# Degree products of a GRU message-passing kernel in three row groups, with n and z kept in PSUM

## The edit

- The degree rows and the bias weights are held three times, at partitions 0, 32 and 64 (`degl` by three loads of 6 rows in place of two of 3 rows; `WB` set up on 70 rows). The product for psR reads the first copy, that for psI the second, that for psZ the third.
- In `gates` the product into psN now comes ahead of the three degree products.
- tanh writes n into psI, in place of the SBUF tile `rn`; the sigmoid of z writes into psZ, in place of `zz`. VectorE's h - n, z * d and n + d read them there. So psI's first product waits for `updated` of the round before (before: `npre_done`), and psZ's for `zd_done` (before: `z_ready`); `sigmoid_r` waits for `tanh_done` (before: `updated`).
- In the first pass (the code's t = 0) the degree multiplication `times_deg` reads psD in place of the SBUF copy hT, and `turn_dst` waits for it.

The hunks left out hold the same set-up of `WB`, `bm_rep` and `sel` on 70 rows in place of 6.

```diff
@@ -17,6 +17,8 @@
 AHEAD = 5
 MORE = 3
 FIRST = 1
+GROUPS = 3
+BR = (GROUPS - 1) * 32 + 6
 SKIP = float(1 << 20)
 EPS = 1e-5
 ROUND = float(3 << 22)
@@ -93,17 +95,16 @@
         dhT = [sb(f"dhT{k}", [P, SLOTS]) for k in range(2)]
         hT = [sb(f"hT{k}", [P, SLOTS]) for k in range(2)]
         rn = sb("rn", [P, SLOTS])
-        zz = sb("zz", [P, SLOTS])
         dd = sb("dd", [P, SLOTS])
         same = [sb(f"same{k}", [P, SLOTS], BF16) for k in range(2)]
-        degl = [sb(f"degl{k}", [6, SLOTS], BF16) for k in range(3)]
+        degl = [sb(f"degl{k}", [GROUPS * 32, SLOTS], BF16) for k in range(3)]
         deg_rep = [sb(f"deg_rep{k}", [P, SLOTS], U16) for k in range(2)]
         rows = [sb(f"rows{k}", [P, SLOTS]) for k in range(2)]
         lnbuf = [sb(f"lnbuf{k}", [P, SUB, P]) for k in range(LN_RING)]
         WA = [sb(f"WA{t}", [P, 3 * P]) for t in range(2)]
         WD = [sb(f"WD{t}", [P, 3 * P]) for t in range(2)]
         WH = [sb(f"WH{t}", [P, 3 * P]) for t in range(2)]
-        WB = [sb(f"WB{t}", [6, 3 * P], BF16) for t in range(2)]
+        WB = [sb(f"WB{t}", [BR, 3 * P], BF16) for t in range(2)]
         bias = [sb(f"bias{t}", [P, 4]) for t in range(2)]
         idw = sb("idw", [P, 2 * P])
         ident = idw[:, 1:P + 1]
@@ -259,6 +260,9 @@
         def tcol(t):
             return slice(t * P, (t + 1) * P)
 
+        def group(i):
+            return slice(32 * i, 32 * i + 6)
+
         def sub_rows(ap, s):
             a = s * P * SUB
             return ap[a:min(N, a + P * SUB), :].rearrange("(p r) f -> p r f", r=SUB)
@@ -317,9 +321,10 @@
                 b, d = g % NB, g % 3
                 if g >= 3:
                     sp.wait_ge(z_done, g - 2)
-                for r in (1, 2):
-                    sp.dma_start(degl[d][3 * (r - 1):3 * r, :],
-                                 rows_d[r:r + 1, cols(b)].broadcast_to([3, SLOTS])).then_inc(degl_in[d], 16)
+                for i in range(GROUPS):
+                    sp.dma_start(degl[d][32 * i:32 * i + 6, :],
+                                 bass.AP(rows_d.tensor, EP + b * SLOTS, [[EP, 2], [0, 3], [1, SLOTS]]))\
+                      .then_inc(degl_in[d], 16)
 
             def deg_load(g):
                 b, k = g % NB, g % 2
@@ -563,6 +568,7 @@
                 pe.wait_ge(dst_in[k], (b // RING + 1) * 16 * TILES)
                 if b >= 1:
                     pe.wait_ge(hT_ready, b)
+                    pe.wait_ge(scanned, b)
                 for t in range(TILES):
                     last = nc.tensor.transpose(psD[:, tcol(t)], dstbuf[k][:, tcol(t)], ident)
                 last.then_inc(dst_turned, 1)
@@ -583,19 +589,19 @@
                 nc.tensor.matmul(psR[:, :], WA[t][:, r_], aT[v][:, :], start=False, stop=False)
                 pe.wait_ge(scanned, g + 1)
                 nc.tensor.matmul(psR[:, :], WD[t][:, r_], dhT[v][:, :], start=False, stop=False)
-                pe.wait_ge(degl_in[d], (g // 3 + 1) * 32)
-                if b == 0:
-                    pe.wait_ge(w_ready, t + 1)
-                nc.tensor.matmul(psR[:, :], WB[t][:, r_], degl[d][:, :], start=False, stop=True).then_inc(r_done, 1)
-                if g >= 1:
-                    pe.wait_ge(npre_done, g)
-                nc.tensor.matmul(psI[:, :], WB[t][:, n_], degl[d][:, :], start=True, stop=False)
-                if g >= 1:
-                    pe.wait_ge(z_ready, g)
-                nc.tensor.matmul(psZ[:, :], WB[t][:, z_], degl[d][:, :], start=True, stop=False)
                 if g >= 1:
                     pe.wait_ge(rh_done, g)
                 nc.tensor.matmul(psN[:, :], WH[t][:, 2 * P:3 * P], h, start=True, stop=True).then_inc(n_done, 1)
+                pe.wait_ge(degl_in[d], (g // 3 + 1) * 16 * GROUPS)
+                if b == 0:
+                    pe.wait_ge(w_ready, t + 1)
+                nc.tensor.matmul(psR[:, :], WB[t][group(0), r_], degl[d][group(0), :], start=False, stop=True).then_inc(r_done, 1)
+                if g >= 1:
+                    pe.wait_ge(updated, g)
+                nc.tensor.matmul(psI[:, :], WB[t][group(1), n_], degl[d][group(1), :], start=True, stop=False)
+                if g >= 1:
+                    pe.wait_ge(zd_done, g)
+                nc.tensor.matmul(psZ[:, :], WB[t][group(2), z_], degl[d][group(2), :], start=True, stop=False)
                 nc.tensor.matmul(psI[:, :], WA[t][:, n_], aT[v][:, :], start=False, stop=False)
                 nc.tensor.matmul(psI[:, :], WD[t][:, n_], dhT[v][:, :], start=False, stop=True).then_inc(i_done, 1)
                 if t == 1 and b >= 1:
@@ -741,20 +747,18 @@
             def sigmoid_r(g):
                 act.wait_ge(r_done, g + 1)
                 if g >= 1:
-                    act.wait_ge(updated, g)
+                    act.wait_ge(tanh_done, g)
                 nc.scalar.activation(rn[:, :], psR[:, :], ACT.Sigmoid, bias=bias[g // NB][:, 0:1])\
                   .then_inc(r_ready, 1)
 
             def sigmoid_z(g):
                 act.wait_ge(z_done, g + 1)
-                if g >= 1:
-                    act.wait_ge(zd_done, g)
-                nc.scalar.activation(zz[:, :], psZ[:, :], ACT.Sigmoid, bias=bias[g // NB][:, 1:2])\
+                nc.scalar.activation(psZ[:, :], psZ[:, :], ACT.Sigmoid, bias=bias[g // NB][:, 1:2])\
                   .then_inc(z_ready, 1)
 
             def tanh(g):
                 act.wait_ge(npre_done, g + 1)
-                nc.scalar.activation(rn[:, :], rn[:, :], ACT.Tanh, bias=bias[g // NB][:, 2:3]).then_inc(tanh_done, 1)
+                nc.scalar.activation(psI[:, :], rn[:, :], ACT.Tanh, bias=bias[g // NB][:, 2:3]).then_inc(tanh_done, 1)
 
             def evac_rows(b):
                 act.wait_ge(back_done, b + 1)
...
@@ -986,7 +994,9 @@
                     dve.wait_ge(hT_ready, b + 1)
                 else:
                     dve.wait_ge(updated, b + 1)
-                nc.vector.tensor_tensor(dhT[v][:, :], deg_rep[v][:, :], hT[v][:, :] if t == 0 else h1[:, cols(b)],
+                if g >= 2:
+                    dve.wait_ge(z_done, g - 1)
+                nc.vector.tensor_tensor(dhT[v][:, :], deg_rep[v][:, :], psD[:, :] if t == 0 else h1[:, cols(b)],
                                         ALU.mult).then_inc(scanned, 1)
 
             def reset_h(g):
@@ -1005,18 +1015,18 @@
                 dve.wait_ge(tanh_done, g + 1)
                 if t == 0:
                     dve.wait_ge(hT_ready, b + 1)
-                nc.vector.tensor_tensor(dd[:, :], hT[g % 2][:, :] if t == 0 else h1[:, cols(b)], rn[:, :],
+                nc.vector.tensor_tensor(dd[:, :], hT[g % 2][:, :] if t == 0 else h1[:, cols(b)], psI[:, :],
                                         ALU.subtract).then_inc(diff_done, 1)
 
             def update(g):
                 t, b = divmod(g, NB)
                 dve.wait_ge(z_ready, g + 1)
                 dve.wait_ge(diff_done, g + 1)
-                nc.vector.tensor_tensor(dd[:, :], zz[:, :], dd[:, :], ALU.mult).then_inc(zd_done, 1)
+                nc.vector.tensor_tensor(dd[:, :], psZ[:, :], dd[:, :], ALU.mult).then_inc(zd_done, 1)
                 dve.wait_ge(zd_done, g + 1)
                 if t == 1:
                     dve.wait_ge(back_done, g - 1)
-                nc.vector.tensor_tensor(h1[:, cols(b)] if t == 0 else hT[g % 2][:, :], rn[:, :], dd[:, :],
+                nc.vector.tensor_tensor(h1[:, cols(b)] if t == 0 else hT[g % 2][:, :], psI[:, :], dd[:, :],
                                         ALU.add).then_inc(updated, 1)
 
             def root_step(S, T, c, scale, eps):
```

More of the change, by code:

```diff
@@ L156, in build @@
         wihT = [over_h1(2 * 3 * P).rearrange("p (c g) -> p c g", c=2) for _ in range(2)]
-        bm_rep = [over_h1(2 * 6).rearrange("p (c r) -> p c r", c=2) for _ in range(2)]
+        bm_rep = [over_h1(2 * BR).rearrange("p (c r) -> p c r", c=2) for _ in range(2)]
         bias_f = over_h1(3 * P)
@@ L519, in mult_bias @@
                 for c in range(2):
-                    last = nc.tensor.matmul(to[0:6, 0:3 * P], bm_rep[t][:, c, :], wihT[t][:, c, :],
+                    last = nc.tensor.matmul(to[0:BR, 0:3 * P], bm_rep[t][:, c, :], wihT[t][:, c, :],
                                             start=(c == 0), stop=(c == 1))
@@ L864, in _ @@
             nc.vector.memset(carry[0:1, 0:1], 0.0)
+            nc.vector.memset(sel[0:BR, :], 0.0)
             for a in (f_src, f_dst, near[:, 1, :]):
@@ L904, in _ @@
                     last = nc.vector.tensor_copy(bm_rep[t][:, c, :],
-                                                 bcol[:, 2 * t + c:2 * t + c + 1].broadcast_to([P, 6]))
+                                                 bcol[:, 2 * t + c:2 * t + c + 1].broadcast_to([P, BR]))
             last.then_inc(bm_ready, 1)
@@ L940, in _ @@
             dve.wait_ge(consts, 2)
-            link(nc.vector.tensor_tensor(sel[0:6, 0:3], ident[0:6, 0:3], ident[0:6, 3:6], ALU.add))
+            for i in range(GROUPS):
+                one = ident[group(i), 32 * i:32 * i + 6]
```

(14 more changed lines are left out.)

## The computation

```python
for t in range(2):                       # W_msg (2, 256, 256), W_ih (2, 384, 256), W_hh (2, 384, 128)
    m_in = jnp.concatenate([h[src], h[dst]], axis=-1)
    m = m_in @ W_msg[t].T + b_msg[t]
    agg = jax.ops.segment_sum(m, dst, num_segments=n_nodes)
    gi = agg @ W_ih[t].T + b_ih[t]
    gh = h @ W_hh[t].T + b_hh[t]
    ir, iz, inn = (gi[:, :hd], gi[:, hd:2 * hd], gi[:, 2 * hd:])
    hr, hz, hn = (gh[:, :hd], gh[:, hd:2 * hd], gh[:, 2 * hd:])
    r = jax.nn.sigmoid(ir + hr)
    z = jax.nn.sigmoid(iz + hz)
    n = jnp.tanh(inn + r * hn)
    h_new = (1.0 - z) * n + z * h
    h = jnp.where(has_msg, h_new, h)     # deg > 0
x = _layernorm(x + h)                    # x (100000, 128) f32, 25000 edges sorted by dst, hd = 128
```

## Baseline

| | before |
|---|---|
| median of 3 runs | 1113.23 us |
| the profiled execution, its own time | 1111.45 us |
| its span | 1109.7 us |
| TensorE matmul busy | 1037.3 us (93%) |
| VectorE busy | 866.7 us (78%) |
| ScalarE busy | 763.0 us (69%) |
| GpSimd busy | 790.9 us (71%) |
| granted TensorE clock, mean | 0.974 |
| degree products, 98 of each: psR, psI, psZ | 37.9, 36.9, 37.1 us |
| TensorE, psZ's degree product waiting for the sigmoid of z | 10.7 us in 14 waits |

### One profiled run, no edit

The page is one execution under the profiler, slowest core; times in us unless marked ns, Lnnn a source line. Parts: engine busy times, 40 slices in busy tenths (PEclk is TensorE's granted clock), DMA queues, the critical chain, the costliest instruction groups (busy, mean ns, idle before and its releaser), DMA issues.

```text
span 1109.7 us, 15479 instructions
## 1 busy us (share of the span) xinstructions
PE 1037.3 (93%) x3895; PEld 503.4 (45%) x3895; DVE 866.7 (78%) x2172; ACT 763.0 (69%) x1904; POOL 790.9 (71%) x791
## 2 busy tenths in 40 slices
PE   4899999999999999999959899999999999999990
PEld 2444454445454454544424444444544454454440
DVE  4889988888878888788847887777877877878862
ACT  1396887999988999889957765555556555554331
POOL 6777777777777777775027377777777777777775
PEclk9899999999999999999979999999999999999995
DMA  6799899999999999999867544344334434333310
GB/s 208 240 313 362 286 311 340 314 375 347 318 341 320 362 348 337 323 331 349 294 225 226 168 125 114 115 128 120 116 119 122 116 118 126 117 112 100 104 53 30
DMA packets 125229, 246.04 MB, mean 222 GB/s; under 512 B 25742, under 2 KB 62521, under 8 KB 125140
## 3 DMA queue, kind: packets, MB, share of 16 engines
q1 hardware_dynamic: 96820, 193.47, 50.7%
q0 software_dynamic: 25088, 49.87, 15.3%
q10 hardware_dynamic: 3232, 1.72, 0.6%
HBM read 143.64 MB, written 102.88 MB: 222 GB/s over the span
## 4 chain that ended last, share of the span: by engine, by line
PE 50%; ACT 20%; DVE 18%; issue 7%; DMA 3%; POOL 1%; SPq 1%; ACTq 0%; DVEq 0%; POOLq 0%
ACT lnbuf L771 11%; PE psN L598 5%; DVE st L881 4%; PE psI L599 4%; PE psI L600 4%; PE psR L581 4%; PE psR L583 4%; PE psZ L603 4%; PE psR L585 4%; PE psZ L605 4%; PE psZ L604 4%; PE psV L633 2%; PE psS L558 2%; ACT psV L793 2%; PE psH L619 2%
## 5 line engine op out<-in xcount | busy, mean ns | idle before, releaser
L771 ACT ACTIVATE lnbuf<-lnbuf,small 128x128 f32<-128x128 f32 (+1 forms) x784 | 321.7, 488 | 13.8 <-DVE small L1038 13.7
L445 POOL DMA_INDIRECT srcbuf<-h_rows,pos x196 | 193.1, 985 | 113.2 <-DMA h_rows<-rows 53.7
L477 POOL DMA_INDIRECT out_rows<-h,idx x196 | 201.1, 1026 | 75.6 <-issue 52.5
L445 POOL DMA_INDIRECT dstbuf<-in_x,idx x192 | 194.8, 1015 | 58.5 <-issue 57.0
L445 POOL DMA_INDIRECT srcbuf<-in_x,idx x192 | 192.5, 1003 | 60.0 <-issue 57.0
L757 ACT ACTIVATE rn<-rn,bias 128x512 f32<-128x512 f32 x98 | 70.7, 722 | 127.6 <-DVE rn L1001 127.2
L881 DVE BATCH_NORM_STATS2 st<-lnbuf 128x6 f32<-128x256 f32 x392 | 148.1, 419 | 1.9 <-DMA lnbuf<-in_x 1.8
L745 ACT ACTIVATE rn<-psR,bias 128x512 f32<-128x512 f32 x98 | 66.7, 681 | 93.4 <-PE psR L589 78.1
L977 DVE TENSOR_TENSOR_SCAN aT<-same,aT,psS 128x512 f32<-128x512 bf16 x96 | 122.1, 1272 | 1.8 <-PE psS L558 1.8
L752 ACT ACTIVATE zz<-psZ,bias 128x512 f32<-128x512 f32 x98 | 66.5, 679 | 69.1 <-PE psZ L605 69.1
L1015 DVE TENSOR_TENSOR dd<-zz,dd 128x512 f32<-128x512 f32 x98 | 67.4, 688 | 55.0 <-ACT zz L752 54.9
(11 more groups left out here) (189 smaller groups left out, 1827.2 us busy)
## 6 DMA issues: line engine op xcount, KB each, us to landing
lnbuf<-in_x SPq DMA_DIRECT2D x97, 512.0 KB, 7.4
out_rows<-lnbuf SPq DMA_DIRECT2D x97, 512.0 KB, 6.6
same<-rows_d SPq DMA_DIRECT2D x98, 128.0 KB
deg_rep<-deg_d SPq DMA_DIRECT2D x98, 128.0 KB
h_rows<-srcbuf SPq DMA_DIRECT2D x49, 256.0 KB
xd_spill<-dstbuf SPq DMA_DIRECT2D x49, 256.0 KB, 5.2
h_rows<-rows SPq DMA_DIRECT2D x49, 256.0 KB
dstbuf<-xd_spill SPq DMA_DIRECT2D x49, 256.0 KB, 2.7
```

The costliest lines, as they stand in the source:

```text
L445: nc.gpsimd.indirect_dma_start(out=buf[:, tcol(t)], out_offset=None, in_=rows_of, in_offset=bass.IndirectOffsetOnAxis(ap=index(t), axis=0) ...
L477: nc.gpsimd.indirect_dma_start(out=out, out_offset=bass.IndirectOffsetOnAxis(ap=idx[:, 2, c:c + 1], axis=0), in_=h1[:, tcol(c)], in_offset ...
L771: last = nc.scalar.activation(lnbuf[s % LN_RING][0:n, r, :], lnbuf[s % LN_RING][0:n, r, :], ACT.Identity, bias=small[v][0:n, 4, c:c + 1], ...
```

## Expected

The prediction took TensorE to bound the kernel, busy for 93% of the span. From 1113 us it took 20 us for the second pass and 8 us for the first, giving 1085 us, range 1068 to 1115.

## On the chip

The edit cost 0.66% of the run time.

The changed kernel took 1120.66 us (median of 6 runs, 1118.12 to 1125.79) beside 1113.69 us for the kernel before: a ratio of 1.0066, 95% interval 1.0048 to 1.0085. It is slower by 0.5 to 0.85%, where 1085 us was forecast. The profiled execution took 1118.12 us, with a span of 1116.2 us.

A forecast was written before the change was run, and what follows sets the result against it.

The forecast's parts named there:

- That TensorE bounds the kernel, at 93% busy: Whole kernel: TensorE sets the time, busy 93% of the span, with the gate products of 98 rounds in one queue.
- That three row groups take 0.42 us out of a round: Three degree products of a round: side by side about 0.33 us instead of 0.75, 41 us less over 98 rounds.
- Second pass 20 us gained: Last 49 rounds: the update ends before the degree products need it, so no wait and 49 x 0.42 = 20 us gained.
- First pass 8 us gained: First 49 rounds: shorter products outweigh TensorE's new waits for VectorE's late update, put at 8 us gained.
- That the next update comes relatively earlier when TensorE stands: First pass: ScalarE and VectorE run on while TensorE waits, so waits shrink from the 1.8 and 1.6 us read.
- That the operands moved to PSUM bring nothing themselves: VectorE's operations on n and z: on PSUM they take about what they take on SBUF, so no gain.
- The strongest way to the slow side, the waits of the update as read, 1132 us: First pass: waits add 1.2 us a round less 0.42, 39 us lost against 20 gained; slower had chance 0.16.

## Afterwards

### Why the prediction was wrong

**What the measured outcome comes from.** The changed kernel is 0.66% slower, 7 us (1120.7 against 1113.7 us). The largest part with a run of its own is the third copy of the degree rows that three row groups need: with the copies but without any concurrency, the kernel before took 1.0050 times its time, 5.6 us more (3.8 to 7.5). The other parts nearly cancel. n and z in PSUM with their late waits (and with them psN's product ahead and the degree multiplication on psD), put on top of the copies, brought the ratio to 1.0102; the concurrent products on top of that brought it back to 1.0066. These parts don't simply add: the concurrent products on top of the copies alone, with n and z in SBUF, brought it from 1.0050 to 1.0142. The 41 us that they take out of TensorE's queue don't reach the end, since TensorE doesn't set it alone in either pass.

**That TensorE bounds the kernel, at 93% busy.** Half right, and the root of the miss. In the first pass it sat at 9 tenths, but ScalarE was within a few per cent of the pace: with a quarter of ScalarE's layernorm work left out and TensorE's untouched, the kernel before took 1092.0 us instead of 1113.3, its first pass 508.2 us instead of 526.6. In the second pass GpSimd's gathers and scatters ran almost back to back: 467.6 us from its first scatter to its last, of which it stood idle over 0.4 us at a time for only 3.3 us.

**That three row groups take 0.42 us out of a round.** Right: the rounds of the second pass went from 10.25 to 9.82 us, and the three products started within 0.01 us.

**Second pass 20 us gained.** This term was too large, as the step on TensorE was wrong here. TensorE's part of the pass shrank by 10.1 us, but from first to last scatter only 4.4 us were gained (467.6 to 463.2 us), because GpSimd, with 3.3 us of pauses to lose, then worked without one. With one scatter in four left out, the changed kernel took 1107.8 us and the chain of waits went back to TensorE.

**First pass 8 us gained.** This is the step that failed most, in its sign. The first pass grew by 8.8 us (526.6 to 535.4), and the first scatter came 10.9 us later. With the copies alone the first scatter came 7.0 us later, a cost that the sum didn't have at all. The rest is put down to the late wait net of the saving. TensorE's products shrank by 20.1 us, but its waits grew from 14.2 to 31.3 us, and the lower clock cost 14.1 us in place of 7.5. The forecast took the wait from two rounds, 1.8 and 1.6 us, and then discounted it. The cost sat in a few rounds where VectorE came to the update late: waits of 5.1, 4.3 and 4.0 us, and behind the first of them the clock at half for about 7 us. In that round the update began no later than before the change (at 115.1 us against 115.7), but TensorE's queue didn't need it then. With a quarter of ScalarE's layernorm work left out of both kernels, the changed one had the longer first pass by 13.7 us.

**That the next update comes relatively earlier when TensorE stands.** Right for ordinary rounds: the two looked at waited 1.39 and 0.78 us, where 1.8 and 1.6 us were read off the kernel before. It says nothing on the rare late ones.

**That the operands moved to PSUM bring nothing themselves.** Right for VectorE's durations (688 ns for z times d before, 686 after), wrong for the kernel. With the row groups and n and z in SBUF, the kernel took 1129.7 us: GpSimd had 57 operations over 1.1 us in the second pass, against 19 before, and needed 478.9 us from first scatter to last. Adding n and z in PSUM, and the degree multiplication on psD, brought them to 22 and 464.5 us, and the kernel to 1124.8 us. What one engine's operand gives back shows in another engine's rows.

**The strongest way to the slow side, the waits of the update as read, 1132 us.** It had the right direction and the right wait, but it lost 39 us in the first pass, where 8.8 were lost. It was one of two costs, and the other, the third load, was seen in the diff and not priced. The prediction put 0.16 on slower.

**What stays open.** That the copies act through SyncE's queue is argued from its issue time and from the chain that ended last, not isolated; the third load, the wider form of each and the set-up on 70 rows weren't run apart. Nor was n and z in PSUM run without the copies. Why TensorE's waits for the sigmoid of z grew by 14 us with the row groups alone (from 10.1 to 24.4 between 33 and 560 us) is explained only in part: they were 15.8 us with the copies alone. A gain of 4 us from psN's product ahead rests on ratios whose intervals touch.

### What to carry to other kernels

When an engine is 90% busy, ask how far the second and third engines are from the same pace before pricing a saving on it: a saving of 41 us bought nothing here, with ScalarE close behind in one pass and GpSimd some 4 us behind in the other. A change that makes a queue's consumer wait for the last link of a chain (the update) rather than its middle must be priced by its latest rounds, not its mean, as a long idle time can cost again through TensorE's clock. And a copy made for a layout trick has a load in some queue: price the load.

### What the runs showed of the hardware

- The issue of the degree rows' loads in SyncE's queue took 0.32 us each as a load of 3 rows (31.2 us for 96) and 0.59 us each as a load of 6 rows from two source rows (85.3 us for 144); they move 3 and 6 KB.
- GpSimd's gathers of the first pass took 1.008 us in the mean before and 0.945 us after. Between 60 and 520 us, 57 of 350 operations were over 1.1 us before and 1 of 346 after, when nearly all of VectorE's two-input operations there had one input in PSUM. Without concurrent products in either, the counts were 59 of 348 with n and z in SBUF and 1 of 342 with them in PSUM.
- Quicker rounds of TensorE made GpSimd slower. Two kernels that differ in nothing but the concurrent products had rounds of 10.25 and 9.83 us in the second pass, and from the first scatter on 20 and 57 operations of GpSimd over 1.1 us; with n and z in PSUM the same step took the count from 4 to 20. That the periods of the two engines slide against each other, so that GpSimd meets VectorE's two-input operations more often, is a guess from these counts.
- A wait of 1.05 us of TensorE in a full queue was followed by the half clock twice in the kernel before, each time costing 1.7 us by the granted clock. So a wait can be paid more than once, but the length of the wait alone doesn't tell: waits of 2.57 and 2.00 us in the changed kernel were followed by a granted clock of 1.00.
